# Second attention: zero columns pair two heads in the value product, scores come first in a step; the third attention's first projection and rope move inside its last step

### What does this kernel compute?

```python
# second attention: 16 heads of 128, latent width 64, rope width 64, window mask by seg_id
kv_c = kv @ W_kvc;  q_c = layernorm(x) @ W_dq
q_nope, q_rope = q_c @ W_uq, rope(q_c @ W_qr);  k_nope, v = kv_c @ W_uk, kv_c @ W_uv;  k_rope = rope(kv_c @ W_kr)
scores = (q_nope . k_nope + q_rope . k_rope) / sqrt(192), masked
x = x + concat_heads(softmax(scores) @ v) @ W_o
# third attention: 32 query heads of 128 in 4 groups, one key and value head each, causal
h = rmsnorm(layernorm(x), ln1_w)
q, k, v = h @ Wq, h @ Wk, h @ Wv;  q, k = rope(q), rope(k)
x = layernorm(x) + causal_attention(q, k, v) @ Wo
```

### What was edited?

The value product pairs two heads in one set of 128 output partitions. The values' tile now holds values, 64 zero columns, values again, for the high and for the low part; columns 0 to 127 are (values, 0) and columns 64 to 191 are (0, values). Head 0 of a pair uses the first, head 1 the second, both add into the same 256 columns, with `split3`. `c` then has one matrix of 128 rows for each pair, and its products in the stage ahead are 4 and not 8. The order of TensorE in a step becomes: scores of the next group, half a projection, values of this group, the other half, half of the next group's transposed probabilities, output of this group, queries of the one after, and the other half of the transposed probabilities. Banks 6, 7, 3 and 2 take the transposed probabilities. The norms of the third attention for batches 0 to 2 are spread over three groups, its norm weight is applied where the transposed rows leave the bank, and all six pieces of its first projection, their copies and the first rope lie inside the last step of the second attention. The norm of the last batch moves between the first transpositions and the first maxima of the third attention.

```diff
-        self.vals = sb("vals", [P, NT, 2, KVC], F32R)
+        self.vals = sb("vals", [P, NT, 2, 3 * KVC], F32R)
-        self.c_hi, self.c_lo = sb("c_hi", [P, H1, D], F32R), sb("c_lo", [P, H1, D], F32R)
+        self.c_hi, self.c_lo = sb("c_hi", [P, H1 // 2, D], F32R), sb("c_lo", [P, H1 // 2, D], F32R)
-    PRODUCTS = 12
+    PRODUCTS = 8
...
             def attend(g):
                 for p in range(2):
                     pe.wait_ge(s_pTl, 4 * g.n + 3 + p)
                     for k in range(2):
-                        for part in (pT_hi, pT_lo):
-                            last = pe.matmul(bank[6 + p][:], vals[:, 2 * g.outer + k].rearrange("p a c -> p (a c)"),
-                                             part[:, k, 2 * p:2 * p + 2, :].rearrange("p h n -> p (h n)"),
-                                             start=k == 0 and part is pT_hi, stop=k == 1 and part is pT_lo)
-                    last.then_inc(s_o, 1)
+                        for j in range(2):
+                            v_hi, v_lo = (vals[:, 2 * g.outer + k, a, j * KVC:(j + 2) * KVC] for a in range(2))
+                            h = 2 * p + j
+                            last = split3(pe, oT_bank[:, p, :], (v_hi, v_lo), (pT_hi[:, k, h, :], pT_lo[:, k, h, :]),
+                                          k == 0 and j == 0, k == 1 and j == 1)
+                last.then_inc(s_o, 1)
             def output(g):
...
-                    for h in range(HG):
-                        head = bass.ds(g.inner * HG * D + h * D, D)
-                        last = split3(pe, Y[:, t * D:(t + 1) * D], (oT_hi[:, h, tokens(t)], oT_lo[:, h, tokens(t)]),
-                                      (c_hi[:].rearrange("p h d -> p (h d)")[:, head],
-                                       c_lo[:].rearrange("p h d -> p (h d)")[:, head]), h == 0, h == HG - 1)
+                    for p in range(2):
+                        pair = g.inner * (HG // 2) + p
+                        last = split3(pe, Y[:, t * D:(t + 1) * D], (oT_hi[:, p, tokens(t)], oT_lo[:, p, tokens(t)]),
+                                      (c_hi[:, pair, :], c_lo[:, pair, :]), p == 0, p == 1)
...
-        TURNED = (bank[3], bank[4], bank[5], bank[2])
+        TURNED = (bank[6], bank[7], bank[3], bank[2])
-        oT_bank = lambda p: bank[6 + p][:].rearrange("p (h n) -> p h n", h=2)
+        oT_bank = bank[3][:].rearrange("p (h n) -> p h n", h=2)
...
             def step(cur, nxt, edge, renew):                 # TensorE
-                turn_probs(cur.n)
-                turn_q(nxt.n)
+                more = nxt.n + 1 < B * NG
+                first = Group(0, 0, 0)
+                scores(nxt)
+                if more:
+                    project(after(nxt), (0,))
+                else:
+                    grouped.project(pe, first, 0)
+                b = ahead.batch(nxt.n, NG + 3)
+                if b is not None:
+                    pe.wait_ge(s_pTl, 4 * nxt.n)
+                    ahead.tensor_turn(pe, b, Y)
                 attend(cur)
-                scores(nxt)
-                b = ahead.batch(cur.n, NG + 1)
+                if more:
+                    project(after(nxt), (1,))
+                else:
+                    grouped.project(pe, first, 1)
+                turn_probs(nxt.n, (0, 1))
                 if b is not None:
-                    ahead.tensor_turn(pe, b, bank[3])
-                project_after(nxt)
+                    pe.wait_ge(ahead.s_lo, KD * b + KD)
                 output(cur)
+                if more:
+                    turn_q(nxt.n + 1)
+                else:
+                    grouped.project(pe, first, 2)
+                turn_probs(nxt.n, (2, 3))
 
             def finish(last):
-                grouped.project(pe, Group(0, 0, 0), 0)
-                turn_probs(last.n)
-                grouped.project(pe, Group(0, 0, 0), 1)
+                first = Group(0, 0, 0)
+                grouped.project(pe, first, 3)
                 attend(last)
+                grouped.project(pe, first, 4)
+                grouped.project(pe, first, 5)
                 output(last)
...
+            def softmaxed(n):                                # VectorE
+                maxima(n, n // NG)
+                rotate(n + 1, (0,))
+                b = ahead.batch(n, NG + 3)
+                if b is not None:
+                    ahead.vector_lo(dve, b, Y)
+                inverse(n, 2)
+                b = ahead.batch(n, NG + 1)
+                if b is not None:
+                    ahead.vector_stats(dve, b)
+                b = ahead.batch(n, NG + 2)
+                if b is not None:
+                    ahead.vector_normalise(dve, b)
+                if n:
+                    outputs_low(n - 1)
+                rotate(n + 1, (1,))
+                inverse(n, 3)
+                if n:
+                    residual(n - 1, (n - 1) // NG)
             def step(cur, nxt, edge, renew):
...
                 q_low(nxt.n)
+                pT_low(cur.n, range(4))
+                softmaxed(nxt.n)
             def finish(last):
-                pT_low(last.n)
+                pT_low(last.n, range(4))
+                grouped.roped(dve, 0)
                 outputs_low(last.n)
+                grouped.roped(dve, 1)
                 residual(last.n, last.outer)
...
         def begin(first):                                    # third attention, VectorE
+            def between():
+                keep_values(0)
+                ahead.vector_normalise(dve, B - 1)
+
             ahead.vector_stats(dve, B - 1)
-            dve.wait_ge(s_const, 64)
-            rope(0, (0,))
-            ahead.vector_normalise(dve, B - 1)
-            rope(0, (1,))
-            scored(0, lambda: keep_values(0))
+            scored(0, between)
         def begin(first):                                    # third attention, ScalarE
-            for m in range(2 * NCH):
-                if m == 2:
-                    ahead.scalar_keep(act, B - 1)
-                project(0, m)
+            ahead.scalar_keep(act, B - 1)
             wo_high(0)
             scored(0, 0)
```

More of the change, by code:

```diff
@@ L806, in tensor_products @@
                 for j in range(2):
-                    h = 2 * n - 8 + j
-                    last = pe.matmul(self.bank(n)[:, j * D:(j + 1) * D], self.uvT2[:, h, :], self.wo[:, h, :],
-                                     start=True, stop=True)
+                    for i in range(2):
+                        h = 2 * (2 * n - 8 + j) + i
+                        last = pe.matmul(self.bank(n)[:, j * D:(j + 1) * D], self.uvT2[:, h, :], self.wo[:, h, :],
+                                         start=i == 0, stop=i == 1)
             last.then_inc(self.s_p, 1)
@@ L829, in scalar_keys @@
         act.wait_ge(self.s_keyc, 2)
-        act.activation(self.vals[:, :, 0, :], self.keys[:, :, 0:KVC], ACT.Copy).then_inc(self.s_vhi, 1)
+        for c in (0, 2 * KVC):
+            act.activation(self.vals[:, :, 0, c:c + KVC], self.keys[:, :, 0:KVC], ACT.Copy).then_inc(self.s_vhi, 1)
     def scalar_products(self, act):
@@ L874, in gpsimd_keys @@
                                ALU.mult).then_inc(self.s_turn, 1)
-        pool.wait_ge(self.s_vhi, 1)
-        pool.tensor_tensor(self.vals[:, :, 1, :], self.keys[:, :, 0:KVC], self.vals[:, :, 0, :].bitcast(F32),
-                           ALU.subtract).then_inc(self.s_vlo, 1)
+        pool.memset(self.vals[:, :, :, KVC:2 * KVC].bitcast(F32), 0.0).then_inc(self.s_vlo, 1)
+        pool.wait_ge(self.s_vhi, 2)
+        for c in (0, 2 * KVC):
+            pool.tensor_tensor(self.vals[:, :, 1, c:c + KVC], self.keys[:, :, 0:KVC],
+                               self.vals[:, :, 0, c:c + KVC].bitcast(F32), ALU.subtract).then_inc(self.s_vlo, 1)
         pool.wait_ge(self.s_turn, 6)
@@ L1455, in over @@
         return put
+    put = over("keys")
+    prob = put("prob", [P, REP, P + S])
+    wo_hi = put("wo_hi", [P, REP, D], F32R)
     put = over("wa_hi")
@@ L1460, in grouped_attention @@
     nmax, rsum, rinv = put("nmax", [P, REP, 2]), put("rsum", [P, REP, 2]), put("rinv", [P, REP, 2])
-    put = over("keys")
-    prob = put("prob", [P, REP, P + S])
     put = over("c_hi")
-    wo_hi, wo_lo = put("wo_hi", [P, REP, D], F32R), put("wo_lo", [P, REP, D], F32R)
+    wo_lo, oT_lo = put("wo_lo", [P, REP, D], F32R), put("oT_lo", [P, REP, S], F32R)
+    put = over("kT_hi")
     rot, roped = put("rot", [P, NR, HD]), put("roped", [P, 2, NR, HD])
+    put = over("q")
     T_hi, T_lo = put("T_hi", [P, NR, S], F32R), put("T_lo", [P, NR, S], F32R)
     pT_hi, pT_lo = put("pT_hi", [P, REP, S + P], F32R), put("pT_lo", [P, REP, S + P], F32R)
-    oT_hi, oT_lo = put("oT_hi", [P, REP, S], F32R), put("oT_lo", [P, REP, S], F32R)
+    put = over(ahead.end[1])
+    oT_hi = put("oT_hi", [P, REP, S], F32R)
     s_wohi, s_wolo = sem("wo_hi_ready"), sem("wo_lo_ready")
@@ L1521, in step @@
                 wo_low(nxt.outer)
-        ahead.gpsimd_rstd(pool, B - 1)
         pool.wait_ge(s_const, 64)
         rotate(0)
```

(115 more changed lines are left out.)

111 lines of the change are left out of this document (52 added, 59 removed).

### What does the profiler show before the change?

One profiled execution on the slowest core, in us unless ns is written; L12 is line 12 of the kernel. 1 busy time (PEld: TensorE's weight loads), 2 busy tenths in 40 slices (PEclk: granted clock), 3 DMA queues, 4 the chain that ended last, 5 costly groups with the idle time before them and its releaser, 6 DMA issues. The chain is left out here.

```text
span 1436.3 us, 22229 instructions
## 1 busy us (share of the span) xinstructions
PE 1275.0 (89%) x7868; PEld 1098.6 (76%) x7870; DVE 1005.4 (70%) x2712; ACT 766.7 (53%) x1977; POOL 473.5 (33%) x604
## 2 busy tenths in 40 slices
PE   3699946899969898986999899899899699999998
PEld 2566625788848787875998899898898578888887
DVE  7599977354567878877887788878888454544444
ACT  1477723433347676755667666676567433333332
POOL 2211123422125443425344534445434112222221
PEclk8899976999979999998999999999999799999999
DMA  7000001122120100000000001000000133223321
GB/s 283 1 1 1 1 27 33 47 83 74 37 79 1 37 1 1 2 1 30 1 7 32 30 2 38 30 2 2 1 1 1 52 106 121 104 103 112 120 103 55
DMA packets 18942, 63.39 MB, mean 44 GB/s; under 512 B 2760, under 2 KB 4488, under 8 KB 17168
## 3 DMA queue, kind: packets, MB, share of 16 engines
q1 hardware_dynamic: 18832, 61.98, 12.4%
HBM read 60.76 MB, written 1.21 MB: 43 GB/s over the span
## 5 line engine op out<-in xcount | busy, mean ns | idle before, releaser
L1028 POOL TENSOR_TENSOR f_w_lo<-f_stage,f_w_hi 128x768 fp32r<-128x768 f32 x49 | 90.9, 1856 | 320.7 <-ACT f_w_hi L1054 320.7
L1501 POOL TENSOR_TENSOR ga_prob<-ga_prob,ga_rinv 128x128 f32<-128x128 f32 (+1 forms) x256 | 120.2, 507 | 184.9 <-DVE ga_rinv L1648 184.9
L1188 DVE TENSOR_TENSOR f_silu_weighted<-bank,f_wb 128x512 f32<-128x512 f32 x96 | 66.4, 691 | 137.4 <-ACT bank L1084 131.7
L84 PE MATMUL bank<-f_h_hi,f_w_hi 128*128 128x512 f32 x392 | 155.6, 397 | 0.0
L86 PE MATMUL bank<-f_h_hi,f_w_lo 128*128 128x512 f32 x392 | 155.5, 397 | 0.0
L85 PE MATMUL bank<-f_h_lo,f_w_hi 128*128 128x512 f32 x392 | 154.6, 394 | 0.0
L1092 ACT ACTIVATE f_act_hi<-bank 128x512 fp32r<-128x512 f32 x98 | 58.6, 598 | 162.9 <-DVE bank L1192 162.9
L1194 DVE TENSOR_TENSOR f_act_lo<-bank,f_act_hi 128x512 fp32r<-128x512 f32 x98 | 67.7, 691 | 75.2 <-ACT f_act_hi L1092 75.2
L84 PE MATMUL bank<-f_w_hi,f_act_hi 128*128 128x256 f32 x392 | 111.5, 284 | 2.9 <-DVE f_act_lo L1194 2.9
L1566 ACT ACTIVATE ga_prob<-ga_prob,ga_nmax 128x128 f32<-128x128 f32 (+1 forms) x256 | 112.6, 446 | 0.0
L86 PE MATMUL bank<-f_w_hi,f_act_lo 128*128 128x256 f32 x392 | 111.7, 285 | 0.0
(11 more groups left out here) (344 smaller groups left out, 4113.6 us busy)
## 6 DMA issues: line engine op xcount, KB each, us to landing
f_wb<-f_w_rows SPq DMA_DIRECT2D x40, 512.0 KB, 4.1
f_stage<-in_f_weights SPq DMA_DIRECT2D x49, 384.0 KB, 3.1
ga_stage_w<-in_ga_w SPq DMA_DIRECT2D x4, 1280.0 KB, 5.7
ga_stage_wo<-in_ga_wo SPq DMA_DIRECT2D x4, 1024.0 KB, 5.6
la_wo<-in_la_wo SPq DMA_DIRECT2D x1, 2048.0 KB, 15.7
x<-in_x SPq DMA_DIRECT2D x1, 1024.0 KB, 5.1
la_ctxT<-in_ctxT SPq DMA_DIRECT2D x1, 1024.0 KB, 6.9
qa_mask<-in_mask SPq DMA_DIRECT2D x1, 1024.0 KB, 10.6
```

The lines of the kernel that those rows point to most:

```text
L84: pe.matmul(out, ah, bh, start=start, stop=False, skip_group_check=True)
L1028: pool.tensor_tensor(w_lo[j][:], stage[j][:], w_hi[j][:].bitcast(F32), ALU.subtract).then_inc(s_lo, 1)
L1188: dve.tensor_tensor(sgw[:], GATE[c][:], wb[r % NWB][:, c * CH:(c + 1) * CH], ALU.mult).then_inc(s_sgw, 1)
L1501: pool.tensor_tensor(prob[:, h, cols], prob[:, h, cols], rinv[:, h, t:t + 1].broadcast_to([P, cols.stop - cols.start]), ALU.mult).then_inc ...
```

### What were the times without the change?

| what | value |
|---|---|
| median of three runs | 1438.11 us (1437.9 to 1438.25) |
| profiled execution, its span | 1438.13 us, 1436.3 us |
| TensorE, VectorE, ScalarE, GpSimd busy, whole span | 89%, 70%, 53%, 33% |
| second attention's groups: first start of the GpSimd scaling (line 1974) | 427.0 us |
| the same, first of the last group, and its last | 631.0 us, 634.0 us |
| 536 to 588 us, inside the groups: TensorE, VectorE, ScalarE, GpSimd busy | 46.31, 43.80, 35.19, 20.34 of 52.00 us |
| granted clock of TensorE there (share of full speed) | 1.00 |
| 639.3 to 675 us, start of the third attention: TensorE, VectorE busy | 21.01, 26.83 of 35.70 us |
| granted clock there | 0.81 |

### What was expected?

The prediction took the second attention to be bound by TensorE with waits on the softmax between its products. Groups 21, boundary 7 and stage ahead 1 us sum to 29 us, so 1409 us, 8 times in 10 between 1398 and 1421.

### Faster or slower?

New time over old: 0.9815, so faster.

The changed kernel takes 1412.55 us (median of 4 runs, 1410.74 to 1413.9), the kernel before 1438.01 us (1437.83 to 1438.25): a ratio of 0.9815, 95% interval 0.9801 to 0.9829, or 25.5 us less. The forecast was 1409 us, with a range of 1398 to 1421. The profiled execution after is the fastest of the four (1410.74 us, span 1408.9 us), so the two spans differ by 27.4 us.

What follows compares the result with a forecast made beforehand.

Steps and rivals of the forecast that it cites:

- the softmax would run under other work: Second attention: with scores first, softmax runs under value product, half a projection and output; most of 1.2 us waiting a group goes.
- The term of the groups: Second attention's fifteen periods: 13.6 us each falls to 12.3 us, 1.3 to 1.4 us less each, 21 us in all.
- the 9.1 us and the 10.7 us ahead of the value product: Second attention: TensorE idle for scaled probabilities and low parts in 16 groups, 1.2 us a group, read as softmax waits.
- An average period of 12.3 us: Second attention: new period, with TensorE at about 12 us and VectorE nearly level, each batch's norms sticking out somewhat.
- the pairing saves 0.5 us a group on TensorE: Second attention: value product grows 1.9 to 2.9 us, products with c shrink 2.9 to 1.4 us; 7 us in all.
- The boundary's 7 us: Start of the third attention: projection and rope beside the last value product, last batch's norm moved; net 7 us saved.
- The estimate of 14 to 15 us: Boundary, last low probabilities to first low keys: what is left of 26 us, with the output weights' copy exposed.
- the 3 to 5 us that this norm was to give back: Boundary: last batch's norm, put ahead of the first maxima and beside GpSimd's subtraction, gives 3 to 5 us back.
- The stage ahead: Stage before the second attention: four products fewer are hidden under expert work, 1 us at most saved.
- The rival, a ring through banks and VectorE of 14.5 us a group: Second attention: adds 13 us, eats the boundary's 7 us, ends at about 1444 us; slower by over 0.2% had chance 0.04.

### Why was the prediction right in its sum and wrong in some of its parts?

The time, 1412.55 us, is 3.5 us above the forecast of 1409 us and inside its range. The forecast gave 21 us to the groups of the second attention, 7 us to the boundary behind it (the start of the third attention) and 1 us to the stage ahead, where `c`, the matrix folded from W_uv and W_o, is prepared. The two profiled executions show 15.4, 7.4 and 3.4 us, of 27.4 us between them. One term was too large and another too small, so that the sum came this near is in part luck.

The main cause of the gain is the new order in the second attention: TensorE takes the next group's scores first, VectorE takes the maxima ahead of the low parts of the outputs, and the softmax runs beside other products. The fifteen periods of its groups went from 205.0 to 189.6 us. In a group without a norm the order, with the rest of the change, is worth 0.64 us and the fewer columns of the pairing 0.46 us. The pairing without the new order made the kernel slower, 1446.88 us against 1438.97 us. No run has the new order without the pairing, so what it would be worth alone is not shown.

- **That the softmax would run under other work was right.** TensorE's wait for scaled probabilities went from 9.1 to 0.3 us. A group without a norm went from 12.76 to 11.66 us, and TensorE is busy 11.54 us in it. With four products of 256 columns added to each group of the changed kernel the period became 12.12 us, so TensorE's own work sets it.

- **The term of the groups was mis-sized, 21 us forecast and 15.4 us measured, because half of the waiting was misread.** The forecast counted the 9.1 us and the 10.7 us ahead of the value product together as waits on the softmax, 1.2 us in each of 16 groups, most of which would go. A group without a norm had only 0.46 us without work in TensorE. Of the 10.7 us, 10.4 us lay in the six groups that carry a batch's statistics or norm, because these stood in VectorE's order ahead of the low parts of the probabilities. In the changed kernel they stand ahead of the low parts of the outputs, and TensorE waits 1.7 to 2.0 us there in the same six groups, 11.0 us in all: this wait moved and did not go. An average period of 12.3 us was taken, with each batch's norms sticking out "somewhat"; it measured 12.64 us. VectorE's busy time was read for how full it is, when it was the place in its queue that cost. With the norms put behind the subtraction that makes these low parts, and nothing else changed, the six periods fell from 13.5 us and more to 12.4 to 12.7 us, the fifteen to 182.1 us, a saving of 22.9 us against the kernel before, and the kernel to 1404.92 us. The forecast's own arithmetic leaned to the high side too: 13.6 less 12.3 us, 15 times, is 19.5 us and not 21 us.

- **That the pairing saves 0.5 us a group on TensorE was right only behind the new order.** The prediction counted it as a term of its own. With the pairing alone, in the old order, the kernel took 1446.88 us, 0.5% more than before. There the value product lies between one softmax and the next maxima, and it grew; the output lies beside the softmax, and it shrank. From the first maxima to the last transposed probabilities stayed 7.8 us, with the wait up from 0.41 to 1.72 us, and from there to the next maxima went from 4.99 to 5.72 us. In the new order the softmax has enough work beside it, and the 0.46 us come in full. Order and pairing are thus not a sum of two gains: the pairing alone costs time, and behind the new order it is a gain.

- **The boundary's 7 us were right in size, 7.4 us, with two omissions that nearly offset each other.** The estimate of 14 to 15 us from the last low probabilities to the first low keys measured 15.4 us (26.4 us before). The last batch's norm left this stretch: its second step alone had taken 5.11 us there, beside a subtraction of GpSimd, and takes 0.61 us in its new place. Of the 3 to 5 us that this norm was to give back, about 3 us show up to the first maxima of the third attention. It was forecast to run beside GpSimd's subtraction and ran behind it; the copy of the values' high part was held in its place, 1.74 us where it otherwise takes 0.28 us. Two parts that the forecast left out nearly offset each other: the last low probabilities come 2.8 us later behind the last group's first maxima (10.5 against 7.7 us), and from the third attention's first maxima to its first transposed probabilities are 1.9 us less. With the first projection, the rope and that norm put back behind the second attention the kernel took 1421.46 us.

- **The stage ahead was wrong: 1 us at most forecast, 3.4 us measured.** The step that failed was that four products fewer would be hidden under expert work. TensorE had to wait for the high part of the last `c` before it went on with the experts, 4.08 us before and 1.18 us now, and behind the longer wait its granted clock fell to 0.50, which cost about 1 us more; ahead of these waits the changed kernel lost 0.45 us. The pairing alone shows nearly the same gain (184.1 us against 187.3 us for that stretch).

- **The rival, a ring through banks and VectorE of 14.5 us a group, did not come.** Only the period from 491.9 us, with a norm, was over 14 us, and there the clock had fallen, as told below.

### What carries over to other kernels?

Before counting a saving on the busiest engine, mark which of its pieces lie beside a wait and which on the chain that closes the loop: in the old order here, 1.4 us less beside the softmax gained nothing and 1 us more on the chain cost 0.7 us. First give the latency enough independent work, and only then cut columns. A side task on an engine that is not full still costs where it stands ahead of the one short instruction that the busiest engine waits for, so it goes behind that instruction; here moving two blocks of lines was worth 8 us. And before counting on a wait to go, look in which groups it lies: a mean over 16 groups here hid that half of it lay in six, and what stood behind it.

### What did the runs show of the hardware that was not expected?

A wait of TensorE can cost twice. In the changed kernel TensorE idled from 497.3 to 499.1 us ahead of an output, and about 1 us after it had begun again its granted clock fell. Stretches of 1 us (busy times, granted clock behind GpSimd's):

```profile
498.00:499.00 1.00, 0.00 (x0) 0.00 (x0) 1.00 (x4) 1.00 (x3) 0.06 (x1) 1.00 0.00 0
499.00:500.00 1.00, 0.88 (x7) 0.88 (x8) 0.87 (x5) 0.02 (x1) 0.13 (x1) 1.00 0.00 0
500.00:501.00 1.00, 1.00 (x7) 1.00 (x7) 0.00 (x0) 0.00 (x0) 1.00 (x2) 0.55 0.00 0
501.00:502.00 1.00, 1.00 (x7) 1.00 (x6) 0.68 (x1) 0.00 (x0) 0.60 (x1) 0.50 0.00 0
502.00:503.00 1.00, 1.00 (x7) 1.00 (x6) 0.21 (x2) 0.60 (x1) 0.00 (x0) 0.50 0.00 0
503.00:504.00 1.00, 1.00 (x9) 1.00 (x8) 0.84 (x2) 0.82 (x2) 0.00 (x0) 0.75 0.00 0
504.00:505.00 1.00, 1.00 (x11) 1.00 (x10) 1.00 (x3) 0.86 (x2) 0.00 (x0) 1.00 0.00 0
```

It stood at 0.50, the level of 1.2 GHz, for most of the four stretches from 500 to 504 us. That group took 14.76 us, the two others with a norm, whose waits were 1.81 and 1.98 us at a granted clock of 1.00, took 13.62 and 13.79 us: so about 1 us more, and not each time. The other kernels show the same: the granted clock fell to 0.50 behind one of three waits of 1.94 us in the kernel before (a period of 15.90 us against 14.64 us), behind two of three waits of 1.80 to 1.97 us with four products added to each group, and behind the 4.08 us for `c` in the stage ahead of the kernel before. It stayed at 1.00 behind the 1.18 us for `c` in the changed kernel. With the norms behind the low parts of the outputs the granted clock was 1.00 in all these groups.

The other is VectorE beside GpSimd. The copy of the values' high part (line 1684) took 1.74 us at the boundary where its median is 0.28 us. GpSimd's timeline of the changed kernel beside it:

```profile
635.05 4.56 POOL L1506 TENSOR_TENSOR ga_wo_lo<-ga_stage_wo,ga_wo_hi 128x2048 fp32r<-128x2048 f32 x1
```

The copy began at 638.01 us and ended at 639.75 us, 0.14 us after GpSimd's subtraction. In the kernel before, the same subtraction lay beside the last batch's norm, in the chain between the two ropes. GpSimd's and VectorE's timeline of the kernel before, then VectorE's of the changed kernel, where the norm comes behind the subtraction:

```profile
653.20 4.54 POOL L1495 TENSOR_TENSOR ga_wo_lo<-ga_stage_wo,ga_wo_hi 128x2048 fp32r<-128x2048 f32 x1
653.31 5.11 DVE L1413 SCALAR_TENSOR_TENSOR ga_xn<-x,ga_rstd,ga_rms_w 128x256 f32<-128x256 f32 x2
```

```profile
640.78 0.61 DVE L1416 TENSOR_SCALAR ga_xn<-x,ga_rstd 128x256 f32<-128x256 f32 x2
```

The Trainium skill, page "SBUF — State Buffer", section "SBUF: two separate sides", says that VectorE and GpSimd share a pair of ports which one of them holds for a whole instruction while the other blocks; for VectorE it says so of instructions in a 2-port mode, or with two inputs from SBUF while GpSimd's instruction reads SBUF. The trace agrees in that the copy ended with GpSimd's subtraction, and so do two norm instructions of 4.84 us together, with the projection, the rope and the norm put back behind the second attention, which began 0.1 us after a subtraction of 4.54 us on GpSimd (636.79 us). The norm step of the kernel before reads two inputs from SBUF (`x` and the norm weight); that the copy and the changed norm step run in a 2-port mode is not shown here.
